# Turning attention probabilities on TensorE: fp32 products with the identity on 64x64 quadrants in place of 64x128 transposes

### What does this kernel compute?

```python
q = (x @ Wq.T + bq).reshape(B, S, H, HD).transpose(0, 2, 1, 3)      # H = 64, HD = 64, S = 128
k = (x @ Wk.T + bk).reshape(B, S, HK, HD).transpose(0, 2, 1, 3)     # HK = 8
v = (x @ Wv.T + bv).reshape(B, S, HK, HD).transpose(0, 2, 1, 3)
scores = jnp.einsum('bhqd,bhkd->bhqk', q, jnp.repeat(k, G, axis=1)) * scale
scores = jnp.where(allowed[None, None], scores, neg)                # causal
logits = jnp.concatenate([scores, sink], axis=-1)
probs = jax.nn.softmax(logits, axis=-1)[..., :-1]
o = jnp.einsum('bhqk,bhkd->bhqd', probs, jnp.repeat(v, G, axis=1))
return o.transpose(0, 2, 1, 3).reshape(B, S, H * HD) @ Wo.T + bo
```

### Which lines change?

Each 64x128 transpose becomes two products in fp32, each of a 64x64 block of probabilities with the 64x64 identity. The first writes PSUM partitions 0 to 63, the second 64 to 127, so four products can stand in the four quadrants of the array. What is written to `p_t`, and the semaphores, stay as they were.

```diff
@@ transpose_probs(u) @@
                     tile = probs[:, u % P_RING, :]
                     for i in range(6):
+                        at = late_of(i // 2, i % 2) + i % 2 if i < 4 else early_of(i - 4, 0) + 1
                         for a in (0, 1):
                             rows = slice(a * HS, (a + 1) * HS)
-                            at = late_of(i // 2, i % 2) + i % 2 if i < 4 else early_of(i - 4, 0) + 1
-                            ins = pe.transpose(p_t[:, a, i * HS:(i + 1) * HS], tile[rows, at:at + S], g.ident[rows, rows])
+                            for half in (0, 1):
+                                ins = pe.matmul(p_t[half * HS:(half + 1) * HS, a, i * HS:(i + 1) * HS], tile[rows, at + half * HS:at + (half + 1) * HS],
+                                                g.ident[rows, rows], start=True, stop=True)
                             if i == 5:
                                 ins.then_inc(pt_made[a], 1)
```

### What does the profiler show before the change?

How to read it: one execution, slowest core, us unless ns; L and a number is a source line. 1 busy time by engine, 2 the same in 40 slices (tenths; PEclk the granted TensorE clock), 3 DMA queues, 4 the chain that set the end, 5 groups by cost and what they waited for, 6 DMA issues and landing times. The chain is left out here.

```text
span 1536.2 us, 60515 instructions; the slowest of 8 cores (1531.0 to 1536.2 us)
## 1 busy us (share of the span) xinstructions
PE 1397.9 (91%) x23156; PEld 1118.3 (73%) x23156; DVE 1045.0 (68%) x2974; ACT 1085.5 (71%) x5234; POOL 1054.1 (69%) x1564
## 2 busy tenths in 40 slices
PE   5999999999999999999999999999596696988593
PEld 4778888888888888888887888887374465878362
DVE  5777777777777777877777777777462453234455
ACT  4888888888888888888888888888283453323353
POOL 2998988988898888988988898888532232332130
PEclk9999999999999999999999999999798686898695
DMA  7000000000000000000000000000005500000000
GB/s 185 23 10 12 10 11 11 14 7 15 10 10 15 7 13 12 10 10 12 13 7 15 10 10 12 7 7 15 21 1 185 176 1 1 0 1 2 28 1 7
DMA packets 35485, 35.27 MB, mean 23 GB/s; under 512 B 6912, under 2 KB 29440, under 8 KB 34816
## 3 DMA queue, kind: packets, MB, share of 16 engines
q1 hardware_dynamic: 35200, 31.41, 7.5%
HBM read 26.94 MB, written 0.26 MB: 18 GB/s over the span
## 5 line engine op out<-in xcount | busy, mean ns | idle before, releaser
L582 ACT ACTIVATE room<-a_s,a_shift 128x129 f32<-128x129 f32 (+1 forms) x2048 | 680.6, 363 | 169.8 <-DVE a_shift L697 159.8
L525 POOL TENSOR_TENSOR room<-room,a_rden 128x516 f32<-128x516 f32 (+1 forms) x512 | 416.4, 834 | 111.7 <-DVE a_rden L703 109.5
L582 ACT ACTIVATION_READ_ACCUMULATOR room<-a_s,a_shift 128x1 f32 x2048 | 464.0, 227 | 0.0
L696 DVE TENSOR_REDUCE a_shift<-a_s 128x2 f32<-128x258 f32 x512 | 215.4, 421 | 152.2 <-PE a_s L912 146.5
L912 PE MATMUL a_s<-a_keys_queries 64*64 64x128 f32 (+1 forms) x8192 | 223.2, 248 | 1.2 <-issue 1.2
L670 DVE TENSOR_TENSOR a_keys_queries<-a_work,a_bq 128x512 f32<-128x512 f32 x254 | 175.6, 691 | 59.0 <-PE a_work L848 55.8
L535 POOL TENSOR_TENSOR a_oT_l<-room,a_oT_h 128x256 fp32r<-128x256 f32 x256 | 187.2, 731 | 20.5
L912 PEld LDWEIGHTS a_s<-a_keys_queries 64*64 64x64 f32 x8192 | 194.4, 134 | 1.4 <-issue 1.4
L955 PE MATMUL a_po<-room,a_v 128*64 128x256 f32 x1024 | 167.6, 404 | 0.6 <-issue 0.6
L848 PE MATMUL a_work<-a_xT_h,a_wq_h 128*128 128x256 f32 x508 | 162.7, 320 | 2.8 <-issue 1.4
L710 DVE COPY room<-a_pt 128x512 f32<-128x512 f32 (+1 forms) x257 | 163.6, 637 | 2.2 <-PE a_pt L945 2.0
(11 more groups left out here) (501 smaller groups left out, 3096.7 us busy)
## 6 DMA issues: line engine op xcount, KB each, us to landing
a_early_v<-a_v SPq DMA_DIRECT2D x64, 64.0 KB, 2.1
a_xT_raw<-x_turned SPq DMA_DIRECT2D x16, 128.0 KB, 2.4
nx_all<-L_attn_WqT SPq DMA_DIRECT2D x8, 256.0 KB, 9.0
a_x<-x SPq DMA_DIRECT2D x16, 128.0 KB, 2.4
w_f_w<-L_ffn_w1T SPq DMA_DIRECT2D x1, 2048.0 KB, 10.0
w_f_w<-L_ffn_w3T SPq DMA_DIRECT2D x1, 2048.0 KB, 16.1
w_g_keys<-L_attn_keys SPq DMA_DIRECT2D x1, 2048.0 KB, 10.2
room<-L_xattn_a_li_w SPq DMA_DIRECT2D x5, 256.0 KB, 5.8
```

The lines of the kernel that those rows point to most:

```text
L525: ins = pool.tensor_tensor(tiles, tiles, rden[:, u % 2, seg:seg + 4].rearrange("p (h a) -> p h a", a=1).broadcast_to([128, 4, width]), ALU ...
L582: ins = act.activation(probs[:, u % P_RING, to:to + width], s[:, first:first + width], ACT.Exp, bias=shift[:, par, seg:seg + 1], accum_out ...
L696: dve.tensor_reduce(shift[:, par, at:at + 2], score_tiles(u, r, LATE_SINK, L_W), X_AXIS, ALU.max, negate=True)
```

### How fast was the old version?

| what | value |
|---|---|
| time, median of 3 runs | 1548.77 us (1536.93 to 1551.32) |
| the profiled execution | 1538.0 us, span 1536.2 us |
| TensorE (PE) busy | 1397.9 us, 91% of the span |
| weight loads (PEld) busy | 1118.3 us, 73% |
| ScalarE (ACT) busy | 1085.5 us, 71% |
| GpSimd (POOL) busy | 1054.1 us, 69% |
| VectorE (DVE) busy | 1045.0 us, 68% |
| mean granted clock of TensorE | 0.935 to 0.945 over the cores |

### Did it help?

Run time went up by 2.5%.

The changed kernel takes 1582.52 us, median of 4 runs (1582.1 to 1584.07). The kernel before takes 1543.58 us over its 4 runs, the same three and one more. The ratio is 1.025, with a 95% interval of 1.019 to 1.031: slower by about 39 us. The runs of the kernel before lie apart, at 1536.93 and 1538.39 us and at 1548.77 and 1551.32 us, and no run here shows why; against the lower two, to which its profile belongs, the difference is about 45 us. The profiled execution has a span of 1580.5 us, 44.3 us more than the 1536.2 us before.

A forecast was written before the change was run, and what follows sets the result against it. TensorE was taken to bound the self-attention: turning 0.70 us for 0.52 us, less idle time ahead, left 0.09 us, with load allowance 0.10 us per unit; times 256, 26 us on about 1545 us gave 1571 us, range 1543 to 1604 us.

The forecast's parts named there:

- TensorE bounds the self-attention, so what the turning costs passes to the end in every unit.: Self-attention: TensorE busy 299.73 of 300 us, GpSimd next at 262.81, so a unit's extra turning cost counts 256 times.
- The 0.17 us in which the loads stand idle ahead of the transposes: Ahead of the turning: idle from changing 64*64 to 64*128 tiles, comes back; products start at 604.95, transposes at 605.04.
- The new turning streams 768 columns per quadrant, like the scores, so it takes their 0.70 us.: Turning of the probabilities: 6 products x 2 passes x 64 columns per quadrant, about 0.70 us; the transposes held 0.52 us.
- An allowance of 0.01 us per unit for loads not quite hidden: In the turning: a little more for 64-column passes not quite hiding their loads, taking 0.09 us to 0.10 us per unit.
- 0.10 us per unit, 26 us, a time of 1571 us.: Whole kernel: 0.10 us more per unit, times 256, is 26 us on about 1545 us, giving 1571 us.
- The sign: Whole kernel: slower by over 1%, chance 0.62; within 1% 0.30, faster by over 1% 0.08.
- The strongest way to no loss: Turning: passes at best streaming rate, 0.64 us, and shorter wait after; 0.05 us less per unit, 1533 us; no separate chance.
- wait behind: Ahead of the product after the transposes, on another tile shape: this wait shrinks as well; no size of its own.

### Why was the prediction right, and which step missed?

The main cause of the 39 us (1543.58 to 1582.52 us) is that the probabilities are turned by fp32 products in place of transposes: each block then takes two passes, each a weight load and a product, where a transpose took one. As each block was also halved, that makes 48 such pairs per unit for 12. They hold the array for 0.80 us instead of 0.52 us, and a wait of 0.10 us ahead of them went away. That is 0.17 to 0.18 us in each of 256 units, 44 to 46 us, beside a growth of the profiled spans of 44.3 us.

Three runs bound this cause. With the same fp32 products on the old 64x128 tiles the turning took 1.49 us and the kernel 1781.85 us, beside 1537.12 us of the kernel before on that chip, so it is the product that costs, and the quadrants make it cheaper. With products of one bf16 pass on the quadrants it took 0.30 us and the kernel 1482.48 us; there the type changed along with the number of passes. With 48 fp32 pairs that load and stream only 8 columns each it took 0.49 us, and the kernel 1521.4 us in the one run there is, beside 1523.65 us. So the number of pairs by itself gives about what the 12 transposes took; the loss comes from pairs that are many and also hold 64 columns, 0.31 us of their 0.80 us.

- *TensorE bounds the self-attention, so what the turning costs passes to the end in every unit.* Right. In the stretch from 600 to 900 us TensorE is busy 299.7 of 300 us before and 299.5 of 300 after, at the full granted clock in both, and the unit grew by what the stretch grew, 0.17 us. With the 24 products done in one bf16 pass the time fell to 0.964 of the kernel before, so the path runs both ways, until GpSimd sets the pace in some units.
- *The 0.17 us in which the loads stand idle ahead of the transposes comes from the change to 64x128 tiles and is given back.* Right in cause, and from start to start 0.10 us came back, where 0.09 us had been taken. With fp32 products on 64x128 tiles it was there again, and also with products of 8 columns, but not with 64 or 40 columns on quadrants: it goes with the tile shape and not with the transposing. Why 40 columns don't bring it and 8 do stays open. The Trainium skill, "TensorEngine Tiling (Array Packing)", section Restrictions, says that tiling by columns turns the transpose mode for fp32 off; by that rule the quadrants were only to be had together with products. No run here shows it.
- *The new turning streams 768 columns per quadrant, like the scores, so it takes their 0.70 us.* This is the step that missed: it took 0.80 us. Streamed columns were the wrong measure. With half of them the turning still took 0.77 us, and the kernel 1.030 of the kernel before (1582.67 us), where with all of them it had taken 1.025. The scores stream 128 columns in half of their passes and have 32 pairs; the turning has 48 pairs for the same columns. Counted in pairs it is 22 ns each in the scores and 16.7 ns in the turning, so the rate of the scores could not be carried over by columns. An allowance of 0.01 us per unit for loads not quite hidden stood where 0.10 us was missing.
- *0.10 us per unit, 26 us, a time of 1571 us.* The sum came out at 0.17 us, about 44 us by the spans, and the time at 1582.52 us, within the range of 1543 to 1604 us. The sign and the size of the gap ahead were right; the turning was sized 0.10 us too short, of which the allowance covered 0.01 us.
- *The strongest way to no loss, passes at 0.64 us and a shorter wait behind.* Neither half of it came. The turning took 0.80 us, and from the end of its loads to the start of the next product's loads it was 0.07 us before (605.49 to 605.56) and 0.06 us after (608.37 to 608.43), so the wait behind stayed.

The change as made is a step of 0.97 us up, from transposes to products, and of 0.69 us down, from wide tiles to quadrants, with 0.10 us of wait. The Trainium skill, "TensorE: Matmul & The Clock Gate", section Terms, calls the transpose mode "4× faster for FP32". On equal tiles this case shows 0.52 us against 1.49 us, a factor of 2.9.

What stays open: which part of the remaining 0.31 us is the load and which the stream. 64 loaded and 64 streamed columns took 0.80 us, 64 and 32 took 0.77 us, 40 and 64 also 0.77 us, 40 and 32 took 0.66 us, so it is neither simply the longer of the two, nor their sum. The 0.49 us with 8 columns came with the wait of another tile shape, so that floor may not be exactly that of 64-column tiles. Nor do the runs tell whether the floor of 10 ns per pair lies in handing out the instructions or in the array.

### What carries over to other kernels?

Price a chain of small products on TensorE by pairs of load and product, and take the price of a pair from rows of the same tile shape, type and size. Here an fp32 pair cost 62 ns on 64x128 tiles, 16.7 ns on four quadrants with 64 columns each way and 10 ns with 8; a bf16 pair on quadrants cost 12.5 ns. Neither the count of pairs nor the count of columns gave the time by itself. Where a transpose of fp32 can be had, keep it: the identity product doubled the passes, and the quadrants only partly made that good. When tile shapes alternate, look for a wait at the change and count it as a cost of its own; at this one it was 0.10 us from start to start.

### What was not expected of the hardware?

- An fp32 product on a 64x128 tile costs 62 ns per pass with 64 columns streamed, and the transpose of the same shape 43 ns (0.52 us for 12), while on 64x64 quadrants a pass costs 16.7 ns. Half the width and four tiles in place of two made each pass 3.7 times as cheap, near the factor of four that the two would give together.
- 48 pairs with 8 columns each way took 10.2 ns each. The Trainium skill, "TensorE: Matmul & The Clock Gate", section Back-to-back issue gap, has an issue floor of about 25 ns for 1 to 64 columns. Counted over all 48 pairs, that would be 1.2 us, an estimate from that page's figure; the traces show 0.80 us with 64 columns and 0.49 us with 8, so over four quadrants taken together the floor doesn't hold, and the measurement decides. Counted in one quadrant, 12 pairs in 0.49 us are 41 ns each, which lies above it.
